# First attention of a four-layer block: loads of x between context loads, statistics one sequence per turn, opening reordered, small products through PSUM

## What was changed

Loads: the four tensors of the merge come first under a semaphore of their own, then x group 0, context 0, the value weights and the gates; x group 1, context 1 and x group 2 follow, and the others are issued at turns 3, 5, 7, 9 and 11. Input statistics: sequences 4 to 7 before the loop, then one sequence (n + 8) per turn. Opening: filler matmuls before and after the merge; ScalarE does the layer norm of sequence 0 before the keys; TensorE turns x of sequence 0 before the last product of the keys. The row maximum and the reciprocal of the row sum are written to the PSUM bank of the merge and read from there by the small multiplications; the wait for the former residual addition moves from the reciprocal to the multiplication. `keep_busy` is an existing helper.

```diff
--- before.py
+++ after.py
@@ -194,6 +194,7 @@
         ps_xT, ps_k, ps_m, ps_v, ps_s, ps_pT, ps_o = (
             ph.ps(n, [P, 512]) for n in ("ps_xT", "ps_k", "ps_m", "ps_v", "ps_s", "ps_pT", "ps_o"))
         w_loaded, w_step, merged, merge_added = (ph.sem(n) for n in ("weights_loaded", "weight_step", "weights_merged", "merge_added"))
+        merge_loaded, bias_merged = ph.sem("merge_weights_loaded"), ph.sem("bias_merged")
         ctx_loaded = [ph.sem(f"ctx_loaded{i}") for i in range(2)]
         wh_ready, wl_ready, zeroed, ctxh_ready, ctx_split, b_scaled = (
             ph.sem(n) for n in ("w_high_ready", "w_low_ready", "zeroed", "ctx_high_ready", "ctx_split", "bias_scaled"))
@@ -205,31 +206,41 @@
         summed, rs_step, x_biased, x_added, stat_done = (
             ph.sem(n) for n in ("summed", "rs_step", "x_biased", "x_added", "stat_done"))
         on = lambda n: 0 <= n < NB
+        max_raw, rs_raw = ps_m[:, 0:SC], ps_m[:, 8:8 + SC]
+        EARLY = 2 * XG // SC
 
         with nc.Block() as block:
 
             @block.sync
             def _(sp):
-                for dst, src in zip(W + [Bq, Bk, gbv], (wkT, wqT, wv, bq, bk, bvb)):
-                    sp.dma_start(dst[:, :], src).then_inc(w_loaded, 16)
-
-                sp.dma_start(k.gates[:, :], k.g_all).then_inc(g_loaded, 16)
+                for dst, src in ((WkT, wkT), (WqT, wqT), (Bq, bq), (Bk, bk)):
+                    sp.dma_start(dst[:, :], src).then_inc(merge_loaded, 16)
+
+                def load_ctx(b):
+                    sp.dma_start(ctxT[b % 2][:, :], k.ctxT[b]).then_inc(ctx_loaded[b % 2], 16)
 
                 def load_x(g):
                     sp.dma_start(k.X[:, g * XG * D:(g + 1) * XG * D].rearrange("p (c d) -> p c d", d=D),
                                  xd[:, g * XG:(g + 1) * XG, :]).then_inc(x_loaded[g], 16)
 
+                load_x(0)
+                load_ctx(0)
+                for dst, src in ((Wv, wv), (gbv, bvb)):
+                    sp.dma_start(dst[:, :], src).then_inc(w_loaded, 16)
+
+                sp.dma_start(k.gates[:, :], k.g_all).then_inc(g_loaded, 16)
+
                 def store(b):
                     sp.dma_start(k.ctxpD[b], ctx_both[b % 2]).then_inc(ctx_stored[b % 2], 16)
 
-                for b in range(NB):
+                load_x(1)
+                load_ctx(1)
+                load_x(2)
+                for b in range(2, NB):
                     wait(sp, ctx_split, b - 1)
-                    sp.dma_start(ctxT[b % 2][:, :], k.ctxT[b]).then_inc(ctx_loaded[b % 2], 16)
-                    if b == 0:
-                        load_x(0)
-                    if b == 1:
-                        for g in range(1, k.NC // XG):
-                            load_x(g)
+                    load_ctx(b)
+                    if b % 2 == 1 and b // 2 + 2 < k.NC // XG:
+                        load_x(b // 2 + 2)
                     if b >= 2:
                         store(b - 2)
                     if b in (2, 6, 10):
@@ -279,7 +290,8 @@
                     turn(ps_xT, xln).then_inc(x_turned, 1)
 
                 pe.wait_ge(consts, 4)
-                pe.wait_ge(w_loaded, 16 * 6)
+                keep_busy(k, ps_o[:, :], 6)
+                pe.wait_ge(merge_loaded, 16 * 4)
                 for m in range(DH):
                     for h in range(DH):
                         nc.tensor.matmul(ps_m[:, m * D:(m + 1) * D], WkT[:, h * D + m * P:h * D + (m + 1) * P], WqT[:, h * D:(h + 1) * D],
@@ -290,10 +302,11 @@
                             mm = nc.tensor.matmul(ps_w4[:, at * DH + m:at * DH + m + 1], w[:, h * D + m * P:h * D + (m + 1) * P], b[:, h:h + 1],
                                                   start=h == 0, stop=h == DH - 1)
                 mm.then_inc(merged, 1)
+                keep_busy(k, ps_o[:, :], 20)
                 pe.wait_ge(wl_ready, 1)
                 keys(0)
+                turn_x(0)
                 keys_left(0)
-                turn_x(0)
                 turn_x(1)
                 pe.wait_ge(wl_ready, 2)
                 for n in range(NB + 1):
@@ -361,15 +374,15 @@
 
                 act.wait_ge(g_loaded, 16)
                 a.activation(k.gates[:, :], k.gates[:, :], ACT.Tanh).then_inc(g_ready, 1)
-                act.wait_ge(w_loaded, 16 * 6)
+                act.wait_ge(w_loaded, 16 * 2)
                 a.activation(Wvp[0][:, :], Wv[:, :], ACT.Copy, scale=A_SCALE).then_inc(wh_ready, 1)
                 act.wait_ge(w_step, 4)
                 a.activation(Wkp[0][:, :], WkT[:, :], ACT.Copy).then_inc(wh_ready, 1)
+                layernorm(0)
                 act.wait_ge(b_scaled, 1)
                 k_high(0)
+                x_high(0)
                 k_low(0)
-                layernorm(0)
-                x_high(0)
                 layernorm(1)
                 for n in range(NB + 1):
                     if on(n - 1):
@@ -533,6 +546,8 @@
                                        op1=ALU.subtract).then_inc(wl_ready, 1)
                 dve.wait_ge(g_ready, 1)
                 v.tensor_scalar(gbv[:, :], gbv[:, :], k.gates[:, gate:gate + 1], None, ALU.mult).then_inc(b_scaled, 1)
+                for n in range(XG // SC, EARLY):
+                    input_statistics(n)
                 x_low(0)
                 for n in range(NB + 1):
                     if on(n - 1):
@@ -540,10 +555,10 @@
                         v.tensor_tensor(vp[(n - 1) % 2][1][:, :], ps_v[:, :], vp[(n - 1) % 2][0][:, :], ALU.subtract).then_inc(v_ready, 1)
                     if on(n):
                         dve.wait_ge(scored, n + 1)
-                        v.tensor_reduce(negmax[:, :], ps_s[:, :].rearrange("p (c t) -> p c t", c=SC), AX.X, ALU.max,
+                        v.tensor_reduce(max_raw, ps_s[:, :].rearrange("p (c t) -> p c t", c=SC), AX.X, ALU.max,
                                         negate=True).then_inc(max_found, 1)
                         dve.wait_ge(max_found, n + 1)
-                        v.tensor_scalar(negmax[:, :], negmax[:, :], scale / A_SCALE, None, ALU.mult).then_inc(max_ready, 1)
+                        v.tensor_scalar(negmax[:, :], max_raw, scale / A_SCALE, None, ALU.mult).then_inc(max_ready, 1)
                     if on(n + 1):
                         x_low(n + 1)
                     if on(n - 2):
@@ -560,19 +575,19 @@
                         extremes(n - 2, k.xhigh, ALU.max)
                     if on(n):
                         dve.wait_ge(p_ready, (n + 1) * SC)
-                        wait(dve, x_added, n * SC)
-                        v.reciprocal(rs[:, :], rowsum[:, :]).then_inc(rs_step, 1)
+                        v.reciprocal(rs_raw, rowsum[:, :]).then_inc(rs_step, 1)
                     if on(n):
                         dve.wait_ge(rs_step, 2 * n + 1)
-                        v.tensor_scalar(rs[:, :], rs[:, :], k.gates[:, gate:gate + 1], 1.0 / (A_SCALE * P_SCALE), ALU.mult,
+                        wait(dve, x_added, n * SC)
+                        v.tensor_scalar(rs[:, :], rs_raw, k.gates[:, gate:gate + 1], 1.0 / (A_SCALE * P_SCALE), ALU.mult,
                                         ALU.mult).then_inc(rs_step, 1)
                         dve.wait_ge(pTh_ready, n + 1)
                         v.scalar_tensor_tensor(out=pTp[1][:, :], in0=ps_pT[:, :], scalar=P_SCALE, in1=pTp[0][:, :], op0=ALU.mult,
                                                op1=ALU.subtract).then_inc(pT_ready, 1)
                     if on(n - 2):
                         extremes(n - 2, k.xlow, ALU.min)
-                    for later in range((2 * n + 1) * XG // SC, min((2 * n + 3) * XG // SC, NB)):
-                        input_statistics(later)
+                    if n + EARLY < NB:
+                        input_statistics(n + EARLY)
                     if due(n, SCALED) is not None:
                         w4_scales(due(n, SCALED))
                     if due(n, ROUNDED) is not None:
```

## What the kernel has to compute

```python
def _L0_xattn_ref(event_f, img_f, Wq, bq, Wk, bk, Wv, bv):
    q = jnp.einsum('bnc,cd->bnd', event_f, Wq) + bq
    k = jnp.einsum('bnc,cd->bnd', img_f, Wk) + bk
    v = jnp.einsum('bnc,cd->bnd', img_f, Wv) + bv
    scale = 1.0 / jnp.sqrt(jnp.asarray(q.shape[-1], dtype=q.dtype))
    scores = jnp.einsum('bqc,bkc->bqk', q, k) * scale
    p_attn = jax.nn.softmax(scores, axis=-1)
    return jnp.einsum('bqk,bkc->bqc', p_attn, v)
...
# x and ctx_1024: (32, 256, 256)
x = x + jnp.tanh(g_xattn[0]) * _L0_xattn_ref(_layernorm(x, axis=-1), ctx_1024, ...)
x = x + jnp.tanh(g_ffn[0]) * _L0_ffn_ref(_layernorm(x, axis=-1), ...)
...
```

## Baseline

| what | before |
| --- | --- |
| time, median of 3 runs | 1705.52 us (1704.89 to 1714.1) |
| profiled execution: time, span of the slowest core | 1703.4 us, 1701.7 us (core 6) |
| busy over the span | PE 83%, DVE 75%, ACT 55%, POOL 28% |
| PE idle before the keys of sequence 0 (12.8 to 19.8 us), granted clock | 7.0 us, 0.61 |
| granted clock, 19.8 to 29.8 and 29.8 to 34.6 us | 0.50, 0.50 |
| transfers of x, 1024 KB each | 8, median 15.5 us from issue to landing |
| last instruction of the attention on DVE starts at | 300.68 us |

### Its profile

How to read it: one execution, slowest core, us unless ns; L and a number is a source line. 1 busy time by engine, 2 the same in 40 slices (tenths; PEclk the granted TensorE clock), 3 DMA queues, 4 the chain that set the end, 5 groups by cost and what they waited for, 6 DMA issues and landing times. The chain is left out here.

```text
span 1701.7 us, 26670 instructions; the slowest of 8 cores (1691.4 to 1701.7 us)
## 1 busy us (share of the span) xinstructions
PE 1415.5 (83%) x9564; PEld 939.7 (55%) x9576; DVE 1279.6 (75%) x2305; ACT 930.0 (55%) x1491; POOL 468.6 (28%) x548
## 2 busy tenths in 40 slices
PE   4698998899999979959987659996896799766698
PEld 3476777355443334428874447875344587534455
DVE  3788998699799979858768548887798855584653
ACT  3366776577487768767733534443772443266231
POOL 2567774000000000004322027877283000104100
PEclk7799999899999989979998879998897898998799
DMA  9222221334335545578957656663600000000000
GB/s 264 80 82 62 72 67 51 124 136 162 132 124 188 188 155 179 174 255 272 306 186 258 213 149 191 193 186 101 235 1 25 13 14 2 1 1 25 1 1 25
DMA packets 107011, 208.15 MB, mean 122 GB/s; under 512 B 14208, under 2 KB 51968, under 8 KB 105856
## 3 DMA queue, kind: packets, MB, share of 16 engines
q1 hardware_dynamic: 106880, 206.45, 37.8%
HBM read 132.94 MB, written 73.40 MB: 121 GB/s over the span
## 5 line engine op out<-in xcount | busy, mean ns | idle before, releaser
L1046 PE MATMUL q4b_ps_u<-X,wuT_high 128*128 128x512 f16 x384 | 114.5, 380 | 6.5 <-PEq L72 2.8
L1046 PE MATMUL q4c_ps_u<-X,wuT_high 128*128 128x512 f16 x384 | 114.2, 379 | 0.8 <-PEq L72 0.8
L1046 PE MATMUL q4a_ps_g<-X,wgT_high 128*128 128x512 f16 x384 | 114.2, 379 | 0.5 <-ACT X L1144 0.5
L265 PE MATMUL att_ps_o<-uq 128*128 128x256 f16 x384 | 55.3, 302 | 36.9 <-issue 32.5
L1596 PE MATMUL q4d_ps_d<-wdT_high,uq 128*128 128x256 f16 x384 | 66.3, 278 | 20.9 <-DVE uq L1541 20.9
L2047 ACT ACTIVATE mlstm_E<-mlstm_ps_a 128x512 f32<-128x512 f32 x96 | 57.2, 596 | 39.6 <-PE mlstm_ps_a L1985 28.7
L2114 DVE TENSOR_TENSOR mlstm_C<-mlstm_ps_qk,mlstm_E 128x512 f32<-128x512 f32 x96 | 65.4, 683 | 11.4 <-PE mlstm_ps_qk L2006 9.0
L1046 PE MATMUL q4a_ps_g<-X,wgT_low 128*128 128x512 f16 x192 | 72.8, 379 | 0.0
L1046 PE MATMUL q4b_ps_u<-X,wuT_low 128*128 128x512 f16 x192 | 72.8, 379 | 0.0
L1046 PE MATMUL q4c_ps_u<-X,wuT_low 128*128 128x512 f16 x192 | 72.8, 379 | 0.0
L1046 PEld LDWEIGHTS q4b_ps_u<-X,wuT_high 128*128 128x128 f16 x384 | 34.8, 98 | 60.3 <-DVE umax L1295 19.8
(11 more groups left out here) (691 smaller groups left out, 4539.9 us busy)
## 6 DMA issues: line engine op xcount, KB each, us to landing
units<-q4a_gate SPq DMA_DIRECT2D x24, 512.0 KB, 2.6
q4b_gate<-units SPq DMA_DIRECT2D x24, 512.0 KB, 4.4
units<-q4b_gate SPq DMA_DIRECT2D x24, 512.0 KB, 5.1
q4c_prod<-units SPq DMA_DIRECT2D x24, 512.0 KB, 4.6
units<-q4c_prod SPq DMA_DIRECT2D x24, 512.0 KB, 5.5
q4d_o<-units SPq DMA_DIRECT2D x24, 512.0 KB, 7.2
values<-q4d_vp SPq DMA_DIRECT2D x32, 260.0 KB, 4.6
mlstm_va<-values SPq DMA_DIRECT2D x32, 260.0 KB, 3.3
```

The costliest lines, as they stand in the source:

```text
L265: mm = nc.tensor.matmul(out[:, c * D:(c + 1) * D], act[i][:, h * S + c * P:h * S + (c + 1) * P], w[j][:, h * D:(h + 1) * D], start=h + t = ...
L1046: mm = nc.tensor.matmul(out[:, b * TB:(b + 1) * TB], weights[:, h * H0 + j * P:h * H0 + (j + 1) * P], xp[:, (part * DH + h) * TB:(part * D ...
```

## Measured

The edit saved 1.0% of the run time.

| what | before | after |
| --- | --- | --- |
| time, median | 1705.61 us (1704.89 to 1714.1) | 1691.51 us (1686.18 to 1781.81) |
| ratio to before, 95% interval | 1 | 0.9898 (0.9874 to 0.9922) |
| profiled execution: span of the slowest core | 1701.7 us | 1684.5 us |
| span, median of the 8 cores | 1698.5 us | 1680.2 us |
| the next phase's first ScalarE instruction, median of the cores | 302.1 us | 282.9 us |

By the ratio the kernel is 17.4 us faster (1705.61 x 0.0102; 13.3 to 21.5 by its interval). The slowest time, 1781.81 us, belongs to a disturbed run, which the ratio leaves out. The first attention ends 19.2 us earlier, and 18.3 us of that are still there in the median span. The ratio puts the time at 1705.61 x 0.9898 = 1688.2 us; that is inside the forecast's range of 1667 to 1691 us, while the plain median of 1691.51 us lies half a microsecond above it.

What follows compares the result with a forecast made beforehand. In the first attention's steady turns it took TensorE as busy 92% and VectorE 90%, with savings reaching the end. Opening turns -23, first scores -8 and later turns +2 gave -29, so 1677 us, 1667 to 1691 in 8 of 10 cases.

Steps and rivals of the forecast that it cites:

- The opening turns: First seven turns of the first attention: one sequence of statistics per turn and x loads spread cut 78.1 to 55 us, -23.
- The first scores: Before the attention's first scores: earlier loads of x and key weights, with fillers holding the clock, give 22 instead of 29.78 us, -8.
- The later turns: Turns up to 23: 0.66 us more statistics each, against some 0.5 us saved by small products read from PSUM; +2 us.
- The strongest way to the other side: Steady turns: VectorE already limits, PSUM saves nothing, statistics add 16 us, keys wait behind layer norm; 1710 us, no separate chance.

## Review

### Why the prediction was right in direction and its gain two thirds too large

The forecast was 29 us less (1677 us), the measurement is 17.4 us less (1691.51 us median, ratio 0.9898). Of the 11.6 us between them 4.7 are in the opening before the first scores and 4.6 in the later turns. The other 2.4 lie between the 19.8 us that the attention's turns gained and the 17.4 us of the ratio, whose interval is 13.3 to 21.5, so they can't be told from nothing. The main cause of the gain is that the input statistics of 28 sequences no longer pile up in turns 0 to 3 of the attention. In the kernel before eight sequences in a turn hold VectorE for 5.3 us just ahead of the low part of the values, and TensorE's output product waits for that, 4.32 us in the second turn and 6.59 us in the third, where 2.4 us of VectorE's scales for the next layer's weights stand in between as well. With the statistics spread and nothing else changed, turns 0 to 7 fell from 76.7 to 61.5 us and the kernel took 1698.78 us, a ratio of 0.9952; with the statistics bunched again and all the rest of the change kept, the ratio was 0.9986 (0.9971 to 1.0001), no gain that can be told.

- **The opening turns, forecast -23 us, measured -23.1.** The forecast named the statistics and the third context behind 7 MB of x, and the time came from there. Spreading the statistics alone brought 15.2 us. The loads brought most of the rest: with x loaded in one go but the statistics spread, turns 0 to 7 took 63.3 us instead of 53.6, because context 2 and a store stood behind the x groups and TensorE idled 12.01 us before one set of keys. In the kernel before that wait lay behind the statistics and cost TensorE 1.33 us on one core and 0.63 us or less on the others. About 1.2 us come from the small products in PSUM, which the forecast counted in the later turns only, so the match to 0.1 us is in part luck. Of the 24.0 us on core 1, 13.5 are idle time and 10.5 are matmuls that run at a clock of 0.96 instead of 0.78.
- **The first scores, forecast -8 us, measured -3.3.** This step failed. It put the first scores at 22 us because the loads of x and of the key weights go first and filler products hold the clock, but didn't add up what lies between. The first group of x was issued 1.9 us earlier (2.68 instead of 4.57 us), and the first statistics, which wait for it, started 2.0 us earlier (12.2 instead of 14.2 us, medians of the cores). From there to the first scores it was 16.05 us before and still 14.34 us after. On core 7 that stretch holds eight statistics (2.71 us), then GpSimd's twelve small steps of the norms, from 16.47 us until 21.95 us, and only then the layer norm; the change leaves all three as they were. The filler products ended at 14.3 us, TensorE idled 4.74 us until 19.04, and the keys took 2.74 us, at half the clock as before. With fillers and reordering taken back together the stretch was 16.05 us again, so they brought 1.7 us of it; the 2.0 us ahead of it are the loads' (each a median of the cores, so they needn't sum to 3.3).
- **The later turns, forecast +2 us, measured +6.6.** This step failed too. It let shorter multiplications on row maximum and row sum pay for the statistics, as both are VectorE time. They aren't the same time. With these small products back in SBUF turns 7 to 24 took 137.5 us, no more than the 138.3 of the changed kernel, though the scaling of the row maximum went from 159 to 496 ns: the 6.8 us of VectorE saved in PSUM turned into 4.9 us more of waiting for ScalarE. With the statistics of those turns cut to 16 columns the stretch fell to 130.6 us, so the statistics are the whole of the growth.
- **The strongest way to the other side**, a kernel limited by VectorE in which every later turn grows by 0.66 us and the opening turns' gain is given back (1710 us), came true in part: PSUM operands saved nothing in the later turns and these grew, by 6.6 / 17 = 0.39 us each. It failed because the opening turns gained 23.1 us, in idle time of TensorE and in clock, and the later turns gave back only 6.6 us.

The 532 ns that the scaling of the row maximum took in the kernel before are a mean of short and long ones: it takes 0.17 us in the second turn of core 6, and 0.72 us where a GpSimd addition starts beside it (at 110.62 us, the addition at 110.60, core 1). The Trainium skill, "SBUF — State Buffer", section "Who interferes with whom", has a single rule: "only the shared port pair causes contention, and it's an exclusive lock". By that rule, an operand in PSUM keeps the multiplication off that pair; the trace agrees, with a mean of 159 ns after, and 0.16 us in each turn looked at. A shorter instruction isn't a shorter turn, though.

### What to carry to other kernels

Work that an engine does ahead of time belongs where its next product isn't waited for, in small portions: 5.3 us of early statistics in one turn made TensorE wait 4.32 us, and the product behind the wait then took 2.72 us at half the clock instead of 1.47 us. Look for the wait that stands behind the one you remove; here the context behind the large loads cost TensorE at most 1.33 us before its keys in the kernel before, and 2.7 to 8.0 us, by core, once the statistics were spread. Count an instruction's saving only if the next wait on its engine is not for somebody else: of 6.8 us saved ahead of such a wait, 4.9 us became waiting.

### What the runs showed of the hardware that was not expected

- Moving a load of x 1.9 us up in the queue moved the start of the first statistics, which wait for it, by 2.0 us in the median, but by 0.0 to 2.8 us on single cores, while each core moved 213 to 258 GB/s (4 to 14 us, after). One core before against another after would have shown 0.8 us.
- Twenty filler products from 9.82 to 14.3 us did not carry the clock to the keys at 19.04 us (core 7): the granted clock was 1.00 between 12 and 16 us, 0.70 between 16 and 20 us and 0.50 between 20 and 28 us, with TensorE idle for 4.74 us ahead of the keys.
- Turns 24 to 31 took 48.5 us in every kernel, on nearly every core; but a wait inside a turn sometimes cost more than itself. On core 7 of the changed kernel the output product behind a wait of 3.69 us took 2.72 us and the keys after it 2.76 us, against 1.47 us each at the full clock. Behind the same wait of 2.8 us on core 1 it took 2.72 us with the small products in PSUM and 1.47 us with them in SBUF.
